# Removing 306 constant matmuls from TensorE's order in a fused two-layer transformer kernel on eight cores

## The edit

The steps `fillT0`, `fillT1` and `fillM0` (numbers 0 to 305) leave the list, and `fill` leaves the code of TensorE. The other steps keep their order, their waits and their operands. The 20 matmuls ahead of the list stay.

```diff
-            def fill(bank):
-                def f(i):
-                    bank_free(e, bank, f"fill{bank}@{i}")
-                    mm(dict(T0=T0, T1=T1, M0=M0, M1=M1)[bank], warm_in[:], warm_in[:, None, :].broadcast_to([P, 4, P]), start=True, stop=True,
-                       skip_group_check=True)
-                return f
-
-            walk(e, dict({f"fill{bank}": fill(bank) for bank in ("T0", "T1", "M0", "M1")}, k0m=k0m, vm=vm, k1m=k1m, ...
+            walk(e, dict(k0m=k0m, vm=vm, k1m=k1m, ...
...
-ORDER = """hstats@0 vm@0 masks@0 k0m@0 ... hnorm@0 xbias@0 fillT0@0 ... fillT0@15 hturn@0 hT@0 vkeep@0 fillT0@16
-... fillT0@27 k1m@0 ...
-... zfs@2 fillT0@296 fillT0@297 fillT0@298 fillT0@299 down@0 fturn@2 end@0 fT@1 fillT0@300 fillT0@301 up@1 acts@1 half@1 fillT0@302
-fillT0@303 fillT0@304 fillT0@305 down@1 end@1""".split()
+ORDER = """hstats@0 vm@0 masks@0 k0m@0 ... hnorm@0 xbias@0 hturn@0 hT@0 vkeep@0
+k1m@0 ...
+... zfs@2 down@0 fturn@2 end@0 fT@1 up@1 acts@1 half@1 down@1 end@1""".split()
```

More of the change, by code:

```diff
@@ L1298, in down @@
                 mm(M1[:, 2 * P:3 * P], kk[:], Wt["wv"], start=True, stop=True, skip_group_check=True).then_inc(s["f_v"], 1)
-            def fill(bank):
-                def f(i):
-                    bank_free(e, bank, f"fill{bank}@{i}")
-                    mm(dict(T0=T0, T1=T1, M0=M0, M1=M1)[bank], warm_in[:], warm_in[:, None, :].broadcast_to([P, 4, P]), start=True, stop=True,
-                       skip_group_check=True)
-                return f
-            walk(e, dict({f"fill{bank}": fill(bank) for bank in ("T0", "T1", "M0", "M1")}, k0m=k0m, vm=vm, k1m=k1m, vs0=spread(0), vs1=spread(1), vs2=spread(2), wgm=wgm, wm0=merged(0), wm1=merged(1),
+            walk(e, dict(k0m=k0m, vm=vm, k1m=k1m, vs0=spread(0), vs1=spread(1), vs2=spread(2), wgm=wgm, wm0=merged(0), wm1=merged(1),
                          wm2=merged(2), wu0=upright(0), wu1=upright(1), b12t=b12t, hturn=hturn, hq=hq_, sa=scores(0), sb=scores(1),
@@ L1332 @@
 WARM = 20
[L1333 to L1376, removed]
@@ L1377 @@
-fillT1@210 fillT1@211 fillT1@212 fillT1@213 fillT1@214 fillT1@215 fillT1@216 fillT1@217 fillT1@218 fillT1@219 fillT1@220 fillT1@221 pt1@0
-tk@17 vroot@2 pt2@0 pc@1 pc@2 fillM1@222 val1@0 tk@18 val2@0 tk@19 z2s@2 tk@20 fillM1@223 fillM1@224 fillM1@225 fillM1@226 fillM1@227
-fillM1@228 fillM1@229 fillM1@230 lturn@2 lT@2 fillM1@231 fillM1@232 ask@2 tk@21 q1c@2 ge@2 less@3 hspread@0 tk@22 fillT0@233 fillT0@234
-fillT0@235 fillT0@236 fillT0@237 fillT0@238 fillT0@239 fillT0@240 fillT0@241 fillT0@242 hS@0 weigh@2 exp1@3 hsc@0 tk@23 fillT0@243
@@ L1381 @@
-fillT0@244 fillT0@245 fillT0@246 fillT0@247 fillT0@248 fillT0@249 fillT0@250 pt0@1 htk@0 pc@3 hexp@0 tk@24 tk@25 hweigh@0 tk@26 fillT1@251
-fillT1@252 fillT1@253 fillT1@254 fillT1@255 fillT1@256 fillT1@257 fillT1@258 fillT1@259 fillT1@260 fillT1@261 fillT1@262 fillT1@263
-fillT1@264 fillT1@265 fillT1@266 fillT1@267 fillT1@268 fillT1@269 fillT1@270 fillT1@271 fillT1@272 fillT1@273 fillT1@274 hwt@0 hwc@0
-fillT1@275 fillT1@276 hatm@0 hsel@0 tk@27 fillT1@277 fillT1@278 hx@0 hpost@0 ge@3 froot@0 zfs@0 part@3 fillT1@279 fillT1@280 fillT1@281
@@ L1385 @@
-fillT1@282 fillT1@283 fillT1@284 fillT1@285 fillT1@286 fillT1@287 fillT1@288 fillT1@289 fillT1@290 fillT1@291 fturn@0 hcol@0 post@0
-fillM1@292 fillM1@293 pt1@1 pt2@1 pc@4 val0@1 pc@5 val1@1 froot@1 zfs@1 val2@1 fturn@1 post@1 fT@0 fillM1@294 fillM1@295 up@0 acts@0 froot@2
-half@0 zfs@2 fillT0@296 fillT0@297 fillT0@298 fillT0@299 down@0 fturn@2 end@0 fT@1 fillT0@300 fillT0@301 up@1 acts@1 half@1 fillT0@302
-fillT0@303 fillT0@304 fillT0@305 down@1 end@1""".split()
+ORDER = """hstats@0 vm@0 masks@0 k0m@0 hroot@0 k0c@0 hshift@0 kblk@0 hnorm@0 xbias@0 hturn@0 hT@0 vkeep@0 k1m@0 hstats@1 hq@0 k1c@0 vs0@0 hqT@0
@@ new lines @@
+kblk1s@0 hroot@1 vs1@0 wmix@0 sa@0 hshift@1 vmask@0 hnorm@1 vmask@1 sb@0 mx@0 vs2@0 subA@0 xbias@1 hturn@1 mx@1 sa@1 hT@1 vmask@2 subB@0
+hq@1 mx@2 exp@0 wgm@0 hstats@2 sb@1 wgcc@0 hqT@1 ta@0 mx@3 tb@0 hroot@2 ca@0 subA@1 cb@0 tc@0 cc@0 subB@1 sa@2 hshift@2 exp@1 v@0 mx@4
+hnorm@2 subA@2 ta@1 nm@0 xbias@2 tb@1 ca@1 hstats@3 sb@2 cb@1 tc@1 hturn@2 mx@5 hroot@3 cc@1 sa@3 hT@2 subB@2 hq@2 hshift@3 mx@6 exp@2 sb@3
+subA@3 hnorm@3 ta@2 mx@7 tb@2 sa@4 subB@3 cb@2 xbias@3 ca@2 v@1 hqT@2 mx@8 exp@3 subA@4 tc@2 nm@1 sb@4 cc@2 ta@3 mx@9 sa@5 ca@3 subB@4 tb@3
@@ new lines @@
+mx@10 exp@4 tc@3 v@2 subA@5 cb@3 cc@3 ta@4 nm@2 tb@4 ca@4 v@3 cb@4 tc@4 nm@3 sb@5 cc@4 ot@0 mx@11 v@4 aT@0 subB@5 exp@5 op@0 nm@4 ta@5
+xadd@0 tb@5 ca@5 sa@6 zstats@0 xown@0 cb@5 tc@5 sb@6 cc@5 mx@12 zroot@0 v@5 subA@6 mx@13 zshift@0 subB@6 znorm@0 sa@7 nm@5 sb@7 exp@6 mx@14
+zbias@0 zturn@0 subA@7 ta@6 zTc@0 mx@15 sa@8 ca@6 subB@7 tb@6 mx@16 tc@6 exp@7 qkva@0 subA@8 qkvb@1 cb@6 qs@0 sb@8 cc@6 qs@1 qkva@2 mx@17
+ta@7 qs@2 qkvb@3 ca@7 subB@8 v@6 qs@3 exp@8 qk@0 tb@7 qk@1 red@0 tc@7 cb@7 sa@9 nm@6 cc@7 qk@2 red@1 v@7 mx@18 qk@3 red@2 subA@9 ta@8 nm@7
@@ new lines @@
+sb@9 ca@8 red@3 soft@0 ot@1 mx@19 sa@10 mexp@0 aT@1 softw@0 tb@8 mx@20 tc@8 cb@8 op@1 subB@9 cc@8 hturn@3 xadd@1 exp@9 v@8 subA@10 xown@1
+hT@3 zstats@1 ta@9 hq@3 nm@8 zroot@1 ca@9 wv@0 tb@9 hqT@3 wv@1 total@0 tc@9 sb@10 cb@9 zshift@1 wv@2 cc@9 znorm@1 total@1 sa@11 mx@21 wv@3
+v@9 total@2 mx@22 subB@10 total@3 subA@11 exp@10 zturn@1 sb@11 nm@9 zTc@1 sa@12 mx@23 qkva@4 subB@11 qkvb@5 mx@24 exp@11 ta@10 qs@4 tb@10
+qs@5 ca@10 qkva@6 subA@12 cb@10 tc@10 qkvb@7 qs@6 cc@10 sb@12 qs@7 qk@4 ta@11 mx@25 v@10 ca@11 qk@5 subB@12 red@4 exp@12 red@5 qk@6 tb@11
@@ new lines @@
+nm@10 tc@11 cb@11 sa@13 cc@11 qk@7 red@6 ta@12 mx@26 tb@12 ca@12 v@11 red@7 cb@12 subA@13 soft@1 mexp@1 tc@12 softw@1 sb@13 cc@12 nm@11 wv@4
+sa@14 mx@27 ot@2 mx@28 v@12 aT@2 wv@5 subA@14 subB@13 op@2 nm@12 exp@13 mturn@0 total@4 wv@6 wm0@0 xadd@2 mT@0 total@5 zstats@2 total@6 wv@7
+ta@13 wt@0 zroot@2 tb@13 ca@13 proj@0 cb@13 total@7 zshift@2 tc@13 res@0 sb@14 cc@13 xown@2 ystats@0 v@13 zbias@1 mx@29 yroot@0 znorm@2
+subB@14 sa@15 ynorm@0 nm@13 exp@14 zturn@2 mx@30 sb@15 zTc@2 subA@15 ta@14 mx@31 tb@14 ca@14 qkva@8 cb@14 subB@15 tc@14 qkvb@9 qs@8 cc@14
@@ new lines @@
+exp@15 yturn@0 qs@9 qkva@10 oT@0 qkvb@11 qs@10 ta@15 qs@11 lg@0 ca@15 qk@8 tb@15 gate@0 tc@15 cb@15 v@14 qk@9 gexp@0 cc@15 gown@0 red@8
+red@9 mturn@1 qk@10 wm1@0 nm@14 mT@1 qk@11 red@10 red@11 v@15 wt@1 soft@2 mexp@2 softw@2 wv@8 proj@1 nm@15 total@8 wv@9 ot@3 wm2@0 res@1
+aT@3 total@9 wv@10 wv@11 total@10 op@3 ystats@1 wt@2 b12t@0 total@11 yturn@1 b12b@0 oT@1 xadd@3 y1t@0 yroot@1 yTc@0 mturn@2 zstats@3 lg@1
+mT@2 zbias@2 wu0@0 gate@1 wu1@0 w12c@0 zroot@3 w12c@1 proj@2 gexp@1 ynorm@1 zshift@3 gown@1 znorm@3 gt@0 res@2 ystats@2 yturn@2 gTc@0
@@ new lines @@
+zbias@3 mb@0 oT@2 mbc@0 zturn@3 yroot@2 lg@2 zTc@3 ynorm@2 gate@2 qkva@12 qkvb@13 gexp@2 qs@12 qs@13 qkva@14 seen0@0 qkvb@15 gown@2 qs@14
+qs@15 moea@0 qk@12 moeb@0 gmix@0 qk@13 red@12 y1t@1 yTc@1 red@13 qk@14 gt@1 gTc@1 gmix@1 mb@1 mbc@1 qk@15 gt@2 gTc@2 red@14 mb@2 red@15
+mbc@2 moea@1 soft@3 mexp@3 moeb@1 softw@3 gmix@2 wv@12 y1t@2 yTc@2 wv@13 total@12 moea@2 gmix@3 total@13 wv@14 moeb@2 wv@15 total@14 gmix@4
+total@15 gmix@5 mturn@3 mT@3 proj@3 res@3 ystats@3 yturn@3 oT@3 lg@3 yroot@3 gate@3 seen1@0 places@0 cap@0 ustats@0 uroot@0 x2s@0 ustats@1
@@ new lines @@
+vroot@0 z2s@0 uroot@1 lturn@0 x2s@1 lT@0 ask@0 q1c@0 qSa@0 ustats@2 vroot@1 qSb@0 z2s@1 keepS@0 uroot@2 x2p@2 tk@0 lturn@1 keepS@1 lT@1 tk@1
+ask@1 q1c@1 less@0 qSa@1 tk@2 qSb@1 exp1@0 tk@3 keepS@2 keepS@3 tk@4 tk@5 tk@6 tk@7 ge@0 less@1 tk@8 weigh@0 exp1@1 tk@9 pt0@0 tk@10 pc@0
+val0@0 tk@11 tk@12 tk@13 tk@14 tk@15 less@2 ge@1 exp1@2 tk@16 weigh@1 x2s@2 pt1@0 tk@17 vroot@2 pt2@0 pc@1 pc@2 val1@0 tk@18 val2@0 tk@19
+z2s@2 tk@20 lturn@2 lT@2 ask@2 tk@21 q1c@2 ge@2 less@3 hspread@0 tk@22 hS@0 weigh@2 exp1@3 hsc@0 tk@23 pt0@1 htk@0 pc@3 hexp@0 tk@24 tk@25
@@ L1391 @@
+hweigh@0 tk@26 hwt@0 hwc@0 hatm@0 hsel@0 tk@27 hx@0 hpost@0 ge@3 froot@0 zfs@0 part@3 fturn@0 hcol@0 post@0 pt1@1 pt2@1 pc@4 val0@1 pc@5
+val1@1 froot@1 zfs@1 val2@1 fturn@1 post@1 fT@0 up@0 acts@0 froot@2 half@0 zfs@2 down@0 fturn@2 end@0 fT@1 up@1 acts@1 half@1 down@1 end@1""".split()
 def kernel(**inputs):
```

## The computation

```python
x = x + _L0_xattn_ref(_layernorm(x), ctx, ctx, mask, Wq, bq, Wk, bk, Wv, bv, Wo, bo)  # 16 heads of 8
x = x + _L0_ffn_ref(_layernorm(x), ...)   # attention over the batch of 4 at each position, then top-1 experts
x = x + _L1_xattn_ref(_layernorm(x), ctx, ctx, Wq1, Wk1)   # keeps the 32 highest of 77 scores
x = x + _L1_ffn_ref(_layernorm(x), ...)   # mixes each token with the one before it
# in _L0_ffn_ref: each expert takes at most 256 tokens, counted over all 2048
loc = jnp.sum((jnp.cumsum(mask1, 0) - 1.0) * mask1, -1); keep = loc < cap
h = jnp.einsum('ecd,edf->ecf', disp, w1) + b1[:, None, :]
y = jnp.einsum('ecf,efd->ecd', h, w2) + b2[:, None, :]
# in _L1_xattn_ref:
cutoff = jax.lax.top_k(scores, 32)[0][..., -1:]
w = jax.nn.softmax(jnp.where(scores >= cutoff, scores, -jnp.inf), axis=-1)
```

## The kernel as it stood

| what | before |
|---|---|
| median of 2 timed runs | 265.71 us (257.93 and 273.48) |
| the profiled execution: its own time | 255.02 us |
| its span, slowest core (cores 247.7 to 253.2) | 253.2 us |
| TensorE (PE) busy | 230.3 us, 91%, 1402 matmuls |
| VectorE (DVE) busy | 202.6 us, 80% |
| ScalarE (ACT) busy | 91.5 us, 36% |
| GpSimd (POOL) busy | 90.6 us, 36% |
| matmuls of line 1304 into psT in group 5 | 71.3 us, x286, 392 ns each |
| chain that ended last, by engine | PE 44%, DVE 27%, POOL 10% |
| mean granted TensorE clock, by core | 0.964 to 0.986 |

### Profiler output for the unedited kernel

How to read it: one execution, slowest core, us unless ns; L and a number is a source line. 1 busy time by engine, 2 the same in 40 slices (tenths; PEclk the granted TensorE clock), 3 DMA queues, 4 the chain that set the end, 5 groups by cost and what they waited for, 6 DMA issues and landing times.

```text
span 253.2 us, 4220 instructions; the slowest of 8 cores (247.7 to 253.2 us)
## 1 busy us (share of the span) xinstructions
PE 230.3 (91%) x1402; PEld 150.8 (60%) x1402; DVE 202.6 (80%) x781; ACT 91.5 (36%) x199; POOL 90.6 (36%) x108
## 2 busy tenths in 40 slices
PE   7847899999999999999999889999998959999995
PEld 4424566798668765888789765344543425454373
DVE  0497958746997999997977997887678999999962
ACT  0231556854553656525563263110003220221021
POOL 0121213200307082718733786726126141340111
PEclk9979859999999999999999999999999985999999
DMA  6689900000000000000000000000000000000000
GB/s 110 162 232 369 324 32 0 1 3 0 3 0 0 4 0 0 3 0 3 1 0 5 0 0 3 0 0 1 3 0 0 1 0 3 1 0 1 0 3 21
DMA packets 2517, 8.15 MB, mean 32 GB/s; under 512 B 619, under 2 KB 1344, under 8 KB 2240
## 3 DMA queue, kind: packets, MB, share of 16 engines
q1 hardware_dynamic: 2064, 6.84, 8.7%
q10 hardware_dynamic: 432, 1.04, 2.0%
HBM read 7.75 MB, written 0.13 MB: 31 GB/s over the span
## 4 chain that ended last, share of the span: by engine, by line
PE 44%; DVE 27%; POOL 10%; issue 6%; DMA 5%; SPq 4%; ACT 3%; POOLq 0%; DVEq 0%; ACTq 0%
PE psM L1126 9%; PE psT L1304 6%; PE psT L1114 6%; DMA weights<-in_weights 5%; PE psS L1102 5%; DVE w1T L915 4%; PE psM L1154 4%; DVE top L913 4%; POOL pair L346 3%; SPq L290 3%; DVE top L708 2%; POOL mo L350 2%; PE psM L1251 2%; PE psM L1304 2%; PE psT L1016 2%
## 5 line engine op out<-in xcount | busy, mean ns | idle before, releaser
L1304 PE MATMUL psT<-warm_in 128*128 128x512 bf16 x286 | 71.3, 392 | 0.0
L1304 PEld LDWEIGHTS psT<-warm_in 128*128 128x128 bf16 x286 | 28.5, 103 | 31.6 <-issue 7.4
L1126 PEld LDWEIGHTS psM<-vblk,pT 128*128 128x128 f32 (+1 forms) x320 | 37.0, 192 | 3.2 <-ACT pT L492 2.1
L1126 PE MATMUL psM<-vblk,pT 128*128 128x81 f32 (+1 forms) x320 | 38.4, 274 | 0.3 <-ACT pT L492 0.2
L708 DVE TENSOR_REDUCE top<-psS 128x8 f32<-128x616 f32 x32 | 25.3, 793 | 4.4 <-PE psS L1102 4.1
L338 POOL TENSOR_TENSOR prod<-qkv 128x512 f32<-128x512 f32 x16 | 19.9, 1270 | 21.9 <-DVE qkv L757 19.8
L1114 PE MATMUL psT<-consts,e 128*128 128x128 f32 (+1 forms) x160 | 24.5, 286 | 0.9 <-ACT e L475 0.5
L1102 PE MATMUL psS<-kblk,q0T 32*128 32x308 f32 x128 | 23.1, 480 | 1.3 <-DVE s L713 0.7
L1114 PEld LDWEIGHTS psT<-consts,e 128*128 128x128 f32 (+1 forms) x160 | 18.7, 146 | 8.9 <-issue 4.7
L475 ACT ACTIVATE e<-s 128x1232 f32<-128x1232 f32 x16 | 19.6, 1228 | 10.9 <-DVE s L720 9.9
L346 POOL TENSOR_TENSOR pair<-vals 128x256 f32<-128x256 f32 x16 | 13.2, 828 | 12.1 <-DVE vals L787 12.0
(11 more groups left out here) (253 smaller groups left out, 389.1 us busy)
## 6 DMA issues: line engine op xcount, KB each, us to landing
w1T<-in_w1T SPq DMA_DIRECT2D x1, 2064.0 KB
w<-in_w SPq DMA_DIRECT2D x1, 2048.0 KB
xs<-in_x SPq DMA_DIRECT2D x3, 256.0 KB, 11.3
weights<-in_weights SPq DMA_DIRECT2D x1, 644.0 KB, 12.3
consts<-in_consts ACTq DMA_DIRECT2D x1, 609.0 KB, 11.9
rows<-in_rows SPq DMA_DIRECT2D x1, 576.0 KB
xs<-in_x ACTq DMA_DIRECT2D x1, 256.0 KB, 6.0
early<-in_early SPq DMA_DIRECT2D x1, 192.0 KB, 5.7
```

Of the source, the lines that this page charges most:

```text
L1126: ins = mm(pv_thrice[:, :, at:at + VB], pT[0:CHUNK[c], u % 2, c], v[:, None, :].broadcast_to([CHUNK[c], 3, VB]), start=(c == 0), stop=(c = ...
L1304: mm(dict(T0=T0, T1=T1, M0=M0, M1=M1)[bank], warm_in[:], warm_in[:, None, :].broadcast_to([P, 4, P]), start=True, stop=True, skip_group_ch ...
```

## Expected

It took the kernel to lose by TensorE's steps at half clock, with VectorE bounding 200 to 225 us; +2.6, +3, +1.2 and +3, together about +9 us on a run of 257.93, gave 267 us, range 258 to 276.

## Measured

The kernel became clearly slower: 289.48 us median of 11 runs (282.46 to 294.73), against 254.50 us median of 10 runs of the kernel before. The prediction was 267 us with a range of 258 to 276, so the direction was right and the loss was three to four times the 9 us forecast. An execution counts by its slowest core, and in the kernel after the cores of one execution differ by 19 to 31 us, so spans of single cores are given beside the medians.

The account below looks back on a forecast made before the run.

Parts of the forecast that it names:

- The start: Up to 26.8 us: 3.9 us of TensorE steps at half clock, +3.9, less 1.3 of fills on the chain: +2.6 us.
- The dense attention from 40 to 140 us has no fills and stays as it is: Attention from 40 to 140 us: holds no fills, so its time was claimed to stay unchanged.
- The middle (148 to 185 us): From 148 to 161 us +3 us, the clock falling only on the way; around output projection and expert places +1.2 us.
- The 9.82 us piece of fills beside the top-32 search is no gain: From 200 to 225 us VectorE's top-32 search bounds the stretch; removing these fills returns perhaps 0.4 us.
- The end: From 240 us on: 3.0 us of fills leave, 6.6 us of TensorE's own steps slow; +3.6 at most, taken as +3.
- The strongest way to the other side: Clock stays up or recovers early in middle and end; fills' 5.3 us come back, only the start loses: about 255 us.

## Review

### Why the direction was right and the size wrong

The main cause of the loss: without the first 31 fills TensorE enters the first layer's attention at 1.2 GHz and on most cores stays there for about 50 us (on core 7 from 22 to 74 us) although it is busy all the time, which costs those cores 18 to 25 us. With the 28 of them in front alone put back, 29 of 32 core spans fell from mostly 280 us to 256 to 267 us. With the three inside the attention alone put back, 27 of 32 were below 275 us. With the 275 later fills alone put back, the kernel still took 278.9 us. The rest of the loss, about 11 us, arises behind the attention, mostly at the low clock.

Step by step, with the stages as measured on one core before and after:

- **The start, forecast +2.6 us, measured +21.5 us. This is the step that failed.** The prediction let only the 3.9 us of steps from 22.9 to 26.8 us run at half clock. It gave no reason why the clock should then be up again; the one return that it had read was that of the kernel before, where the clock fell to 0.50 at 30 us and was back at 1.00 by 38. But the three fills 28 to 30 stand just there. This is core 7 of the kernel before, first its TensorE, then the windows with the return of the clock:

```profile
34.85 1.06 PE L1304 MATMUL psM<-warm_in 128*128 128x512 bf16 x2
35.70 0.63 PE L1114 MATMUL psT<-consts,e 128*128 128x128 f32 x2
36.13 0.63 PE L1304 MATMUL psM<-warm_in 128*128 128x512 bf16 x1
...
36.00:37.00 1.00, 1.00 (x5) 0.38 (x5) 0.00 (x0) 0.62 (x3) 0.00 (x0) 0.60 0.00 0
37.00:38.00 1.00, 1.00 (x9) 0.58 (x7) 0.43 (x1) 1.00 (x2) 0.00 (x0) 1.00 0.00 0
```

  With those three alone put back the clock returned between 36 and 42 us on seven of eight cores. With no fills it stayed at 0.50 until 72 to 75 us on six of eight, with TensorE busy 10.00 us in 10. What the prediction assumed, full clock again at 26.8 us by real steps alone, happened on one core of the eight: on core 3 it was back at 25 us.
- **"The dense attention from 40 to 140 us has no fills and stays as it is": wrong in its first part.** That a stretch holds no fill says nothing about which clock it inherits. Once the clock was up, the stretch was as before: the distance from the first to the fourth add into x1 is 85.6 us in both kernels.
- **The middle (148 to 185 us), forecast +4.2 us, measured +4.3 us to the expert places.** The size held, in both parts: 3.4 us up to the output projection (forecast 3) and 1.0 us from there to the places (forecast 1.2). The clock did fall only on the way, as the prediction had allowed: on core 1 it was at 0.50 from 174 to 181 us, from 188 to 191 and from 198 on, and at 1.00 between. A further 1.3 us on the way to the top-32 search was not in the sum; there VectorE waited 0.77 us for the copy of scores that TensorE delivered later.
- **The 9.82 us piece of fills beside the top-32 search is no gain: right.** From the first step of the search to the last stage it takes 47.35 us before and 47.35 us after. VectorE bounds it, though the chain of waits had put the piece down to TensorE. The 0.4 us that were to come back did not.
- **The end, forecast +3 us, measured +5.4 us: right mechanism, mis-sized.** The prediction took the whole 3.0 us of fills on the chain as time that returns. The chain of the kernel after, and behind it one piece of the chain before, show what stood in their place:

```profile
275.61 0.43 PE psM L1292 x2
276.04 0.44 PE psM L1293 x2
276.50 0.28 ACT ka L599
276.78 0.17 ACT er L601
276.94 0.21 ACT kk L603
277.19 0.79 PE psM L1298 x2
...
246.45 0.86 PE psT L1304 x4
```

  Between the matmuls of lines 1293 and 1298 ScalarE works for 0.7 us, and 0.86 us of fills had stood in that place before: they had mostly filled a wait, not made one. Over the whole stage TensorE's own steps on the chain grew from 6.5 us (core 7 before) to 12.4 us (core 1 after), by 5.9, and 5.4 of that remained as loss. With the last 55 fills put back this stage was back at 10.4 us, from 15.7.
- **The strongest way to the other side** (the clock stays up or recovers by itself in the middle and the end) did not come in. In the middle the clock came and went as said above, and from 199 us on the clock was at 0.50 to the end on every core.
- **The range** had no room for a stage drawn anew on every core. The 104 core spans of the kernel after fall into groups at 258 to 271 us and 278 to 293 us. In the profiled execution core 3, whose low clock ended at 25 us, is in the first group, and the cores where it ended at 72 to 75 us are in the second. All 13 executions have a core of the second group, and the slowest core is the metric.
- **The base:** the forecast added its 9 us to a timed run of 257.93 us, while the median of ten is 254.50. That put 267 us 3.4 us nearer to the result than its sum of losses deserved.

The Trainium skill, page "TensorE: Matmul & The Clock Gate", Part 1, says that the throttled clock is the default and that activity releases it. For the idle stretch the runs agree: 28 matmuls of 512 columns in it repaired most cores, the same 28 with 32 columns each did not (288.2 us). In the attention they show more than that: TensorE was busy 10.00 us in 10 on core 7 from 30 to 70 us, and the clock stayed at 0.50. The same page of the Trainium skill puts the penalty of the ramp below 1% of a typical kernel's span. Here the low stretch at the start cost 21.5 us on a kernel of 254.5, about 8%, and the measurement decides.

### What to carry to other kernels

Before taking out matmuls that only keep TensorE going, look at the granted clock of the first dense stretch behind each idle one, and at what exactly TensorE ran when it rose; do not assume that a busy TensorE at 1.2 GHz gets back to 2.4 GHz soon. Fills are worth their place at the entry to a TensorE-bound stretch (31 of 306 held two thirds of the gain here) and where a chain runs through TensorE (55 held another 5 us); beside a stretch that another engine bounds they were worth nothing in that stretch itself. With eight cores and the slowest as the metric, read every core's span: a median that seems to refute a repair can be one core in eight.

### What the runs showed of the hardware that was not expected

- **A busy TensorE can stay at 1.2 GHz for 50 us.** On core 7 of the kernel after the clock was 0.50 from 10 to 74 us, with TensorE busy all of the time from 22 us on, with score matmuls of 32 rows, transposes and value matmuls in float32. With three bfloat16 matmuls of 128 rows by 512 columns among them the rise came during these or within 2 us behind them, on seven of eight cores. Real steps alone can end it as well: on core 3 of the kernel after, where nothing else ran, the clock rose at 25 us, and with the 28 early fills alone put back it rose on core 6 at 41 us, with no fill later than 20 us.

```profile
24.00:25.00 1.00, 1.00 (x7) 1.00 (x6) 0.00 (x0) 1.00 (x3) 0.00 (x0) 0.55 1.05 345
25.00:26.00 1.00, 1.00 (x14) 0.89 (x12) 0.61 (x1) 0.90 (x3) 0.02 (x1) 1.00 0.94 279
```

  Which property of the real steps keeps the clock down (the score matmuls' few rows, the type, or the gaps between weight load and matmul), and why one core escapes, stays open; no run separated them.
- **Identical programs on the cores of one execution part by 20 us.** Core 3 of the profiled execution left the low clock at 25 us and took 264.4 us, core 7 at 74 us and 282.3 us.
- **The record of the clock can be wrong.** Core 4 of the same execution shows these windows:

```profile
30.00:40.00 10.00, 10.00 (x38) 6.36 (x36) 7.69 (x19) 3.99 (x9) 1.01 (x1) 1.00 0.19 76
40.00:50.00 10.00, 10.00 (x43) 7.67 (x41) 4.81 (x15) 4.50 (x11) 2.28 (x2) 1.00 0.00 0
...
39.67 1.40 PE L1102 MATMUL psS<-kblk,q0T 32*128 32x308 f32 x4
41.00 4.55 PE L1126 MATMUL psM<-vblk,pT 128*128 128x81 f32 x20
```

  The recorded clock is 1.00, but the last two lines, from its timeline, have the durations of the low clock (20 value matmuls in 4.55 us, against 2.46 us in the kernel before), and its span was 283.8 us with a recorded mean clock of 0.825. The Trainium skill, page "TensorE: Matmul & The Clock Gate", Part 1, warns in its note "HAM trace caveats" that the recorded clock events are not always reliable, and this agrees: check the clock against the durations of a known piece.
